# Delta layer output on Trainium2: two of eight state components get their k copied by ScalarE and multiplied on GpSimd

**Profiler page.** How to read it: one execution, slowest core, us unless ns; L and a number is a source line. 1 busy time by engine, 2 the same in 40 slices (tenths; PEclk the granted TensorE clock), 3 DMA queues, 4 the chain that set the end, 5 groups by cost and what they waited for, 6 DMA issues and landing times. The chain is left out here.

```text
span 1746.6 us, 43121 instructions
## 1 busy us (share of the span) xinstructions
PE 1425.1 (82%) x16328; PEld 860.0 (49%) x16328; DVE 1419.2 (81%) x2716; ACT 1013.4 (58%) x2113; POOL 359.2 (21%) x498
## 2 busy tenths in 40 slices
PE   6699999999999999998799959783510029979998
PEld 3145555555555555546489926641100013445998
DVE  7889999899999999953756578799999989986565
ACT  6268888888888888885546667512542210024565
POOL 7600000000000000000513500000000015555045
PEclk9679999999999999999899976797575569989999
DMA  5421111111111110002121237225224110011222
GB/s 142 143 63 34 33 33 34 34 34 33 34 33 33 34 34 3 3 3 84 64 65 16 26 102 173 45 49 144 66 56 122 40 57 0 1 43 41 62 20 26
DMA packets 88287, 90.02 MB, mean 52 GB/s; under 512 B 20592, under 2 KB 71728, under 8 KB 87568
## 3 DMA queue, kind: packets, MB, share of 16 engines
q1 hardware_dynamic: 73696, 77.20, 17.3%
q0 software_dynamic: 9856, 7.81, 3.1%
q10 hardware_dynamic: 4528, 2.23, 0.5%
HBM read 46.42 MB, written 29.77 MB: 44 GB/s over the span
## 5 line engine op out<-in xcount | busy, mean ns | idle before, releaser
L823 DVE TENSOR_REDUCE att_negmax<-att_ps_max 128x1 f32<-128x1024 f32 x512 | 621.4, 1223 | 74.8 <-PE att_ps_max L691 46.7
L811 ACT ACTIVATE att_probs<-att_ps_prob 128x512 f32<-128x512 f32 x1024 | 556.2, 595 | 136.0 <-PE att_ps_prob L708 132.8
L691 PE MATMUL att_ps_max<-av_k_op,av_q_op 81*32 81x512 bf16 x4096 | 414.8, 394 | 12.0 <-PEq L104 8.4
L708 PE MATMUL att_ps_prob<-av_q_op,av_k_op 99*32 99x512 bf16 x4096 | 408.4, 382 | 2.8 <-DMA av_q_op<-att_nm_parts 1.2
L725 PE MATMUL att_ps_acc<-att_probs,att_vq 128*32 128x256 f32 x4096 | 314.0, 379 | 0.0
L691 PEld LDWEIGHTS att_ps_max<-av_k_op,av_q_op 81*32 81x32 bf16 x4096 | 113.8, 97 | 131.5 <-DVE att_negmax L823 28.2
L1272 PE MATMUL moe_moe_ps_up<-moe_moe_xgT,moe_moe_wbuf 128*128 x1328 | 178.3, 278 | 0.0
L708 PEld LDWEIGHTS att_ps_prob<-av_q_op,av_k_op 99*32 99x32 bf16 x4096 | 109.7, 95 | 138.5 <-ACT att_probs L811 78.5
L725 PEld LDWEIGHTS att_ps_acc<-att_probs,att_vq 128*32 128x32 f32 x4096 | 131.3, 111 | 80.5 <-issue 0.5
L1272 PEld LDWEIGHTS moe_moe_ps_up<-moe_moe_xgT,moe_moe_wbuf 128*128 128x128 f32 x1328 | 164.5, 195 | 0.3
L2519 PE MATMUL out_ps_k<-b_slots 128*128 128x512 bf16 x64 | 25.1, 391 | 149.4 <-PEq L104 141.9
(11 more groups left out here) (342 smaller groups left out, 2079.1 us busy)
## 6 DMA issues: line engine op xcount, KB each, us to landing
av_k_op<-terms_k SPq DMA_DIRECT2D x48, 216.0 KB
av_q_op<-terms_q SPq DMA_DIRECT2D x144, 72.0 KB
solve_dec_and_windows<-b_k_lane SPq DMA_DIRECT2D x16, 256.0 KB, 4.4
solve_dec_and_windows<-solve_Xw SPq DMA_DIRECT2D x16, 256.0 KB, 3.7
terms_q<-qkv_parts_q SPq DMA_DIRECT2D x8, 384.0 KB, 3.1
terms_k<-qkv_parts_k SPq DMA_DIRECT2D x8, 384.0 KB, 3.4
all_w_all<-in_f_w SPq DMA_DIRECT2D x24, 128.0 KB, 2.5
all_x<-in_a_x ACTq DMA_DIRECT2D x4, 512.0 KB, 7.5
```

The source lines that it names most:

```text
L691: mm = pe.matmul(ps_max[c * STRIP:(c + 1) * STRIP, n % 2, k * CH:(k + 1) * CH], q_op[s][0:R_ALL, qt // CT, h, at:at + STRIP], k_op[s][0:R_ ...
L708: mm = pe.matmul(ps_prob[c * STRIP:(c + 1) * STRIP, j % 2, :], k_op[s][0:R_END, h, at:at + STRIP], q_op[s][0:R_END, half, h, :], start=Tru ...
L811: act.activation(probs[:, j % PROBS, :], ps_prob[:, j % 2, :], ACT.Exp).then_inc(s_exp, 1)
L823: dve.tensor_reduce(negmax[:, w % 2, a:a + 1], ps_max[:, n % 2, :], AX.X, ALU.max, negate=True).then_inc(s_maxed, 1)
```

**Starting point.**

| what | before |
|---|---|
| time, median of 3 runs (lowest to highest) | 1743.81 us (1740.85 to 1745.85) |
| the profiled execution: its own time / its span | 1748.37 us / 1746.6 us |
| busy over the span: PE, DVE, ACT, POOL | 1425.1 us (82%), 1419.2 (81%), 1013.4 (58%), 359.2 (21%) |
| 1440 to 1455 us (batch 0): PE, DVE, ACT, POOL busy of 15 us | 14.16, 14.86, 0.00, 10.57; granted TensorE clock 1.00 |
| 1485 to 1500 us: PE, DVE, ACT, POOL busy of 15 us | 14.88, 13.43, 1.31, 9.84; granted clock 1.00 |
| 1515 to 1530 us: PE, DVE, ACT, POOL busy of 15 us | 14.71, 14.15, 1.31, 9.84; granted clock 1.00 |

**Task.**

```python
def step(S, inp):
    qt, kt, vt, at, bt = inp
    Sk = jnp.einsum('bhde,bhe->bhd', S, kt)
    S_new = at * S - at * bt * outer(Sk, kt) + bt * outer(vt, kt)
    ot = jnp.einsum('bhd,bhde->bhe', qt, S_new)
    return (S_new, ot)
_, O = jax.lax.scan(step, S0, (q, k, v, a, bgate))
return O @ Wo.T + bo
```

**Modification.** Components 3 and 7 of each batch (`AWAY`) are taken away from VectorE's multiplication: ScalarE copies their spread k from PSUM to a tile `k_sb` in SBUF, and GpSimd multiplies it by u into `kd_sb`, which the scan reads. There is one `k_sb` and one `kd_sb`. The spreads are issued in the order 0, 1, 3, 2, 4, 5, 7, 6, and use the two PSUM tiles by the table `SLOT`, so that components 3 and 2 share one tile and 7 and 6 the other: the spread of 2 (of 6) waits for ScalarE's copy of 3 (of 7). The first two spreads come ahead of the loop, and `STEP` lists which spreads are issued at each step of it, those of components 0 and 1 of the next batch at steps 6 and 7. GpSimd's new product stands behind its product with q of components 0 and 4. VectorE's own order is the same but for the two multiplications that it no longer has.

```diff
--- before.py
+++ after.py
@@ -2459,6 +2459,8 @@
         parts_of_k = k_parts(slots, k)
         St = m.sb("St", [P, 2, S])
         qS = m.sb("qS", [P, 2, S])
+        k_sb = m.sb("k_sb", [P, S])
+        kd_sb = m.sb("kd_sb", [P, S])
         oT = m.sb("oT", [P, S])
         xT = m.sb("xT", [P, S])
         ps_k = [m.ps(f"ps_k{p}", [P, S]) for p in range(2)]
@@ -2467,6 +2469,8 @@
         s_in = m.sems("loaded", B - 1)
         s_k = m.sem("k_spread")
         s_kd = m.sem("kd")
+        s_kcopy = m.sem("k_copied")
+        s_pkd = m.sem("kd_by_gpsimd")
         s_S = m.sem("S")
         s_qS = m.sem("qS")
         s_o = m.sem("o")
@@ -2479,6 +2483,23 @@
         s_raw = m.sem("logits_out")
         block = m.block()
 
+        AWAY = (3, 7)
+        SLOT = (0, 1, 0, 0, 1, 0, 1, 1)
+        ORDER = (0, 1, 3, 2, 4, 5, 7, 6)
+        STEP = ((), (3, 2), (4,), (5,), (), (7, 6), (8,), (9,))
+
+        def spreads_until(b, e):
+
+            return D * b + ORDER.index(e) + 1
+
+        def copies_until(b, e):
+
+            return 2 * b + AWAY.index(e) + 1
+
+        def here_until(b, e):
+
+            return (D - 2) * b + sum(1 for i in range(e + 1) if i not in AWAY)
+
         def tiles(half):
             return range(TB) if half is None else range(half * CT, (half + 1) * CT)
 
@@ -2503,6 +2524,15 @@
                         break
                     pool.tensor_tensor(qS[:, e % 2, :], q[:, b * S:(b + 1) * S], St[:, e % 2, :],
                                        ALU.mult).then_inc(s_qS, 1)
+                    if e in (0, 4):
+                        pool.wait_ge(s_kcopy, copies_until(b, e + 3))
+                        if b == 0:
+                            pool.wait_ge(g.s_u0, 16 * (1 + 2 * R))
+                        else:
+                            pool.wait_ge(s_in[b - 1], 16)
+                        wait_used(pool, s_S, D * b + e + 3 - 3)
+                        pool.tensor_tensor(kd_sb[:, :], u[:, b - 1, :] if b else u0, k_sb[:, :],
+                                           ALU.mult).then_inc(s_pkd, 1)
             for i in range(2):
                 half = slice(i * CH, (i + 1) * CH)
                 pool.wait_ge(s_S, B * D + i)
@@ -2512,11 +2542,13 @@
         @block.tensor
         def _(pe):
             def spread_k(b, e):
-                n = D * b + e
-                wait_used(pe, s_S, n - 1)
+                if e in (2, 6):
+                    pe.wait_ge(s_kcopy, copies_until(b, e + 1))
+                else:
+                    wait_used(pe, s_S, D * b + (-2, -1, None, 1, 2, 3, None, 5)[e])
                 for i in range(2):
                     for j, part in enumerate(parts_of_k):
-                        mm = pe.matmul(ps_k[e % 2][:, i * CH:(i + 1) * CH], spread[:, e, :],
+                        mm = pe.matmul(ps_k[SLOT[e]][:, i * CH:(i + 1) * CH], spread[:, e, :],
                                        part[:, b * S // CH + i, :], start=(j == 0), stop=(j == 2))
                 mm.then_inc(s_k, 1)
 
@@ -2559,9 +2591,13 @@
                                    start=True, stop=True)
                 mm.then_inc(s_log, 1)
 
+            spread_k(0, 0)
+            spread_k(0, 1)
             for b in range(B):
                 for e in range(D):
-                    spread_k(b, e)
+                    for ahead in STEP[e]:
+                        if D * b + ahead < D * B:
+                            spread_k(b + ahead // D, ahead % D)
                     if e >= 2:
                         sum_o(b, e - 2)
                     elif b:
@@ -2589,9 +2625,10 @@
                     dve.wait_ge(g.s_u0, 16 * (1 + 2 * R))
                 else:
                     dve.wait_ge(s_in[b - 1], 16)
-                dve.wait_ge(s_k, n + 1)
-                dve.tensor_tensor(ps_k[e % 2][:, :], u[:, b - 1, :] if b else u0, ps_k[e % 2][:, :],
+                dve.wait_ge(s_k, spreads_until(b, e))
+                dve.tensor_tensor(ps_k[SLOT[e]][:, :], u[:, b - 1, :] if b else u0, ps_k[SLOT[e]][:, :],
                                   ALU.mult).then_inc(s_kd, 1)
+                dve.wait_ge(s_kd, here_until(b, e))
 
             def add(b, half=None):
                 dve.wait_ge(s_y, b + 1 + (half or 0))
@@ -2611,12 +2648,16 @@
                 tok = slice(b * S, (b + 1) * S)
                 for e in range(D):
                     n = D * b + e
-                    spread_u(b, e)
-                    dve.wait_ge(s_kd, n + 1)
+                    if e in AWAY:
+                        dve.wait_ge(s_pkd, copies_until(b, e))
+                        kd = kd_sb
+                    else:
+                        spread_u(b, e)
+                        kd = ps_k[SLOT[e]]
                     wait_used(dve, s_qS, n - 1)
                     if n == B * D - 1:
                         break
-                    dve.tensor_tensor_scan(St[:, e % 2, :], a[:, tok], ps_k[e % 2][:, :], 0.0, ALU.mult,
+                    dve.tensor_tensor_scan(St[:, e % 2, :], a[:, tok], kd[:, :], 0.0, ALU.mult,
                                            ALU.add).then_inc(s_S, 1)
                     if e == 3 and b:
                         add(b - 1)
@@ -2625,7 +2666,7 @@
                 half = slice(i * CH, (i + 1) * CH)
                 if i:
                     dve.wait_ge(s_S, B * D)
-                dve.tensor_tensor_scan(St[:, 1, half], a[:, N - S + i * CH:N - S + (i + 1) * CH], ps_k[1][:, half],
+                dve.tensor_tensor_scan(St[:, 1, half], a[:, N - S + i * CH:N - S + (i + 1) * CH], kd_sb[:, half],
                                        St[:, 1, CH - 1:CH] if i else 0.0, ALU.mult, ALU.add).then_inc(s_S, 1)
             for half in range(2):
                 add(B - 1, half)
@@ -2635,8 +2676,17 @@
         def _(act):
             for b in range(1, B):
                 act.dma_start(u_rows(scr, NW - 1, 1, b), last_u_lanes(slots, 1, b)).then_inc(g.s_ulast, 16)
+            def copy_k(b, e):
+                act.wait_ge(s_k, spreads_until(b, e))
+                wait_used(act, s_pkd, copies_until(b, e) - 1)
+                act.activation(k_sb[:, :], ps_k[SLOT[e]][:, :], ACT.Copy).then_inc(s_kcopy, 1)
+
+            copy_k(0, 3)
+            copy_k(0, 7)
             for b in range(B):
                 last = b == B - 1
+                if not last:
+                    copy_k(b + 1, 3)
                 act.wait_ge(s_o, D * (b + 1))
                 wait_used(act, s_y, b)
                 for i in range(2):
@@ -2645,6 +2695,8 @@
                     ins = act.activation(oT[:, i * CH:(i + 1) * CH], ps_o[:, i * CH:(i + 1) * CH], ACT.Copy)
                     if last or i:
                         ins.then_inc(s_oT, 1)
+                if not last:
+                    copy_k(b + 1, 7)
                 act.wait_ge(s_xturn, b + 1)
                 wait_used(act, s_log, b)
                 for i in range(2):
```

**Forecast.** VectorE was taken to bound the kernel, TensorE close behind. 2.4 us lost over half batches, about 1 us saved in batch 0, perhaps 1 us more per middle batch, partly offset, made about +1 us: 1744.8 us, range 1740 to 1750.

**Effect.** New time over old: 1.0057, so slower.

The changed kernel took 1755.52 us (median of 5 runs, 1753.48 to 1758.35) against 1745.44 us for the kernel before in the same comparison: ratio 1.0057, 95% interval 1.0039 to 1.0076. It is 10 us slower. The profiled execution took 1755.52 us with a span of 1753.8 us.

The account below looks back on a forecast made before the run.

Parts of the forecast that it names:

- VectorE bounds the kernel, with TensorE close behind: Where the change acts: VectorE spends about 3.5 us per component; TensorE 1.29 us per spread and 1.72 us per sum.
- The chain of spread, copy, spread, sum, product and scan: From the end of scan 0 to scan 3, twice per batch: about 8.5 us, where 8.2 us stood before.
- The sum, +1 us: Net of all predicted gains and losses over the kernel: about +1 us, so no change that counts; chance 0.79 within 0.3%.
- 0.3 us for each of eight half batches: Each half batch gives back its 1.2 us gain and loses some 0.3 us more: 8 x 0.3 is 2.4 us.
- 1 us off in batch 0: Batch 0 has no sum ahead of it, which saves about 1 us.
- 1 us more each: TensorE, issuing in order, idles some 1.2 us per copy; its chain may cost each middle batch 1 us more.
- the late spreads of before: VectorE's multiplications idled 3.7 us for late spreads in the kernel before; this was to go partly.
- GpSimd has idle time for 8 more products: GpSimd gets 8 more products of 2.35 us each, for which it has idle time.
- The forecast of the other side: If early sums and products hide the chain, 9.7 us come off except 0.5 us stalls: about 1738 us; 0.12 for over 0.3% faster.

**Why the prediction was wrong.**

The forecast was 1744.8 us, no change that counts, with 1740 to 1750 as the range. The changed kernel took 1755.52 us, a ratio of 1.0057 (1.0039 to 1.0076), 10 us more than before.

Below, `delta_out` is divided into four pieces: the first runs from VectorE's first multiplication through batch 0 to the middle of batch 1, two middle pieces each run from one batch's addition to x to the next (one period), the last ends at the addition of batch 3.

**The main cause** is a wait that the change gave to TensorE, which issues in program order: twice in every batch it now waits for ScalarE. Components 3 and 2, and 7 and 6, share a PSUM tile, so the second spread cannot start until the first is copied out (1.02 us and its handing over, 1.12 us of idle TensorE each time), and all the sums, spreads, projections and transpositions behind it move back. Two kernels show what this costs, both with eight additional matmuls in each of batches 1 to 3, with which the clock stayed at 2.4 GHz in the middle pieces. With the waits the kernel took 1752.64 us, a ratio to before of 1.0059. With the waits taken away (ScalarE then copies a part of q, so that components 3 and 7 are computed from other values) and all work, the GpSimd products and the scans from SBUF kept, it took 1745.45 us, a ratio of 1.0010: 7.2 us less. Of these 6.0 us lie in `delta_out` itself, 2.5 us in each middle piece, 0.8 us in the last and 0.1 us in the first; 1.4 us lie behind it, where nothing was changed. The period went from 34.15 to 31.63 us; it was 32.95 us before the change. So without the wait the change would have gained 1.3 us in a middle batch, and with it the change loses 1.2 us.

What sets the period with the wait is a loop that runs mostly through TensorE: in the changed kernel from the spread of 7 in batch 2 (1513.78 us) to the projection that the next addition waits for (addition at 1540.59 us), 26.8 us in which TensorE is idle only at the two copies, then 7.3 us through VectorE's addition, statistics, multiplication and scan of component 4, for which the next spread of 7 waits. Removing waits elsewhere did not shorten it: a third qS tile, which took away the waits of scans 3 and 7 for GpSimd, left it at 34.15 us.

**VectorE bounds the kernel, with TensorE close behind.** True of the kernel before, and the weak point of the sum: with 2.4 us per batch taken from VectorE, TensorE comes to set the pace, and idle time on TensorE then counts in full.

**The chain of spread, copy, spread, sum, product and scan takes 8.5 us where 8.2 us stood.** About right. From the start of the scan of 4 to that of 7 in batch 0 the changed kernel took 10.71 us (1441.13 to 1451.84), three components of 3.45 us before made 10.35: 0.36 us more, although a multiplication was saved. From the end of the scan of 4 it was 8.42 us. Where TensorE was still busy with the batch before it was longer, 9.16 us from the end of the scan of 0 to the scan of 3 in batch 3.

**The sum, +1 us, is the step that failed.** Its terms were 0.3 us for each of eight half batches, 1 us off in batch 0, and "1 us more each" in the middle batches for TensorE's in-order chain, 3.4 us together. Against this it set that the late spreads of before would partly go, which took off the rest, about 2.4 us. They grew: the idle time of VectorE's multiplications behind a spread went from 3.7 to 7.9 us (6.1 us in a kernel whose clock did not fall). For the middle pieces its terms were large enough, 1.6 us each, with 1.21 us measured at the full clock. The first piece took 1.89 us more where the terms give 0.1 us less. The last had 0.3 us and no term for TensorE's chain, and took 3.14 us more; with three qS tiles and the scans of components 3 and 7 reading PSUM, so that neither GpSimd nor the qS tiles held anything there, it still took 2.24 us more (23.66 against 21.42). And there was no term for a fall of the clock, 2.74 us in the profiled execution.

**GpSimd has idle time for 8 more products.** It had the time and not the access. A scan that reads a and kd both from SBUF and a GpSimd product that reads SBUF exclude each other: whichever comes second stands still until the other ends. In the kernel before, with nothing changed but the place of kd of components 3 and 7, these scans went from 2287 ns to a median of 3428 ns and the kernel from 1743.67 to 1749.73 us (ratio 1.0031, 1.0018 to 1.0044). In the changed kernel it was mostly the product that was held (up to 4.24 us in place of 2.35), and once the last half scan (3.19 in place of 1.28). The prediction had no term for it. The Trainium skill, "SBUF — State Buffer", section "Who interferes with whom", states it: a VectorE instruction with two SBUF inputs contends with a GpSimd instruction that reads SBUF, and the second to issue blocks until the first has finished. The traces agree, with 1.14 us on a scan and up to 1.9 us on a product. While TensorE waits for the copies it does not set the period of the middle batches; in the first piece this exclusion and the two qS tiles together cost 2.9 us (44.13 against 41.20 us when both were out of the way).

**The clock.** The prediction does not speak of it; it was 1.00 through the batches before. In the profiled execution of the changed kernel it fell once from 2.4 to 1.2 GHz, after TensorE had been idle for 2.65 us, and that piece took 2.74 us more than the next (36.90 against 34.16). With TensorE kept busy in that gap by eight additional matmuls the clock did not fall. In both kernels whose scans of components 3 and 7 read PSUM, with two qS tiles and with three, it fell in both middle pieces of the traced execution (36.90 us each), 2.7 us more per kernel than in the changed one. This may be why taking the exclusion away alone left the time at 1755.32 us; no run without the falls shows it. How often the clock falls over many executions was not found: the same gap of 2.65 us came in batch 2 without a fall, and the kernel with the gap filled had a ratio of 1.0059 to before, not below the 1.0057 of the changed kernel.

**The forecast of the other side**, about 1738 us if the chain were hidden, did not come true as the median of any run. The nearest was the one without the waits for the copy, 1745.45 us, where the exclusion was still in place.

For the 10.2 us of the profiled execution this leaves: 2 x 1.21 us from TensorE's loop in the middle pieces, 2.74 us from the fall of the clock, 1.89 us in the first piece (2.9 us of exclusion and qS tiles, less 1.0 us saved) and 3.14 us in the last, of which 2.24 us stayed when exclusion and qS wait were gone. How these 2.24 us divide was not separated.

**What to carry to other kernels.**

Before work is moved from the bounding engine, write down the period of the engine that comes next, with every wait that the move gives it: an engine that issues in order pays for a buffer's release with its whole queue. A tile shared by two consecutive steps, where the first must be copied out, is such a wait. And moving an operand from PSUM to SBUF is a change of its own: ask which scan or product now reads SBUF twice, and whether GpSimd is reading it at that time.

**What the runs showed of the hardware.**

- A `tensor_tensor_scan` of 128x1024 f32 takes 2.29 us whether its second input is in PSUM or in SBUF; with both inputs in SBUF and a GpSimd product in progress it took up to 3.43 us, and a product that began 0.16 us behind such a scan took 4.2 us in place of 2.35. VectorE's multiplications with one input in PSUM stayed at 1.21 us beside GpSimd.
- TensorE's clock fell to 1.2 GHz after idle times of 2.65 to 2.88 us in some batches and not in others: in one execution it fell after a gap of 2.65 us and did not after the same gap a batch later, and the kernel with three qS tiles had gaps of 2.65 to 2.88 us and no fall. One fall of 7 us cost 2.7 us on this path.
- Taking away waits on VectorE and GpSimd did not shorten a period that ran through TensorE: 34.15 us with two qS tiles or three, and 36.90 us, with the clock falling, in the kernel where no scan waited for GpSimd.
